# An adaLN retention block on one core: first weights in two transfers, zero matmuls behind the first transposes, the last unit finished by tile, and all five instruction orders written anew

**Profile.** How to read it: one execution, slowest core, us unless ns; L and a number is a source line. 1 busy time by engine, 2 the same in 40 slices (tenths; PEclk the granted TensorE clock), 3 DMA queues, 4 the chain that set the end, 5 groups by cost and what they waited for, 6 DMA issues and landing times.

```text
span 269.5 us, 5128 instructions
## 1 busy us (share of the span) xinstructions
PE 251.8 (93%) x1958; PEld 238.4 (88%) x1958; DVE 174.5 (65%) x344; ACT 121.5 (45%) x249; POOL 138.5 (51%) x160
## 2 busy tenths in 40 slices
PE   7398997899999999999989999999999999999992
PEld 7376796699899999999979999999999999899992
DVE  3389898988798557575576575677574765662311
ACT  2435954585427533744535336532454364142320
POOL 2383256249653656465253672785464439453532
PEclk9779999999999999999999999999999999999999
DMA  6999400100010011010010100010000401010001
GB/s 175 368 387 346 159 1 2 40 0 4 0 41 0 4 39 39 2 40 2 0 39 12 29 2 1 2 39 2 1 2 0 117 2 39 2 39 2 31 9 39
DMA packets 11295, 13.90 MB, mean 52 GB/s; under 512 B 1156, under 2 KB 9348, under 8 KB 11016
## 3 DMA queue, kind: packets, MB, share of 16 engines
q1 hardware_dynamic: 11272, 13.58, 15.6%
HBM read 9.64 MB, written 2.11 MB: 44 GB/s over the span
## 4 chain that ended last, share of the span: by engine, by line
PE 74%; DVE 9%; POOL 5%; issue 4%; DMA 3%; SPq 2%; ACT 2%; POOLq 0%; DVEq 0%; ACTq 0%
PE pu L312 29%; PE pacc L312 13%; PE pa L312 6%; PE pheads L312 6%; PE pb L312 3%; PE pheads L319 3%; PE pheads L413 2%; DMA raw_qkvg<-w_qkvg 2%; PE pheads L437 2%; POOL rso L808 2%; PE pacc L362 1%; PE pheads L439 1%; PE pu L362 1%; PE pstate L312 1%; PE pb L398 1%
## 5 line engine op out<-in xcount | busy, mean ns | idle before, releaser
L312 PE MATMUL pu<-h_hi,w_hi 128*128 128x256 f32 x256 | 73.6, 287 | 0.0
L312 PE MATMUL pu<-h_hi,w_lo 128*128 128x256 f32 x256 | 72.4, 283 | 0.0
L312 PE MATMUL pu<-h_lo,w_hi 128*128 128x256 f32 x256 | 72.4, 283 | 0.0
L848 POOL TENSOR_TENSOR hid_lo<-hid,hid_hi 128x512 fp32r<-128x512 f32 x32 | 43.2, 1351 | 34.0 <-ACT hid_hi L795 33.8
L312 PEld LDWEIGHTS pu<-h_hi,w_hi 128*128 128x128 f32 x256 | 49.1, 192 | 0.4
L312 PEld LDWEIGHTS pu<-h_lo,w_hi 128*128 128x128 f32 x256 | 49.1, 192 | 0.0
L312 PEld LDWEIGHTS pu<-h_hi,w_lo 128*128 128x128 f32 x256 | 49.1, 192 | 0.0
L312 PE MATMUL pacc<-w_hi,hid_hi 128*128 128x256 f32 x128 | 37.4, 292 | 0.7 <-POOL hid_lo L848 0.7
L790 ACT ACTIVATE silu<-pu 128x512 f32<-128x512 f32 x32 | 18.9, 592 | 39.4 <-PE pu L312 39.1
L312 PE MATMUL pacc<-w_lo,hid_hi 128*128 128x256 f32 x128 | 36.2, 283 | 0.0
L312 PE MATMUL pacc<-w_hi,hid_lo 128*128 128x256 f32 x128 | 36.2, 283 | 0.0
(11 more groups left out here) (126 smaller groups left out, 611.8 us busy)
## 6 DMA issues: line engine op xcount, KB each, us to landing
raw<-w SPq DMA_DIRECT2D x4, 512.0 KB, 10.8
out<-xres SPq DMA_DIRECT2D x8, 256.0 KB, 2.2
qb<-qkt SPq DMA_DIRECT2D x28, 64.0 KB, 2.0
xres<-x SPq DMA_DIRECT2D x1, 1536.0 KB, 13.6
raw_w<-w SPq DMA_DIRECT2D x1, 1024.0 KB, 8.0
wmod_sb<-wmod SPq DMA_DIRECT2D x1, 1024.0 KB, 9.6
gates<-gate_dram SPq DMA_DIRECT2D x1, 1024.0 KB
xres<-x SPq DMA_DIRECT2D x2, 256.0 KB, 4.3
```

The lines of the kernel that those rows point to most:

```text
L312: mm = pe.matmul(ps, a, c, start=start and n == 0, stop=stop and n == len(ops) - 1, skip_group_check=True)
L848: pool.tensor_tensor(hid_lo[:, k % 2], hid32[:, k % 2], hid_hi[:, k % 2].bitcast(F32), ALU.subtract).then_inc(p_hid.sem, 1)
```

**Timings so far.**

- median of 3 runs: 271.81 us (271.38 to 272.1)
- the profiled execution: its own time, its span: 271.29 us, 269.5 us
- PE busy: 251.8 us (93%)
- DVE, POOL, ACT busy: 174.5, 138.5, 121.5 us
- bytes read and written in HBM: 9.64 and 2.11 MB

**Reference program.**

```
sa, ca, ga, sb, cb, gb = silu(c) @ wmod            # six rows of 256 per batch
ga, gb = sign * max(abs, 0.25)
h = layernorm(x) * (1 + ca) + sa
q, k = rope(h @ Wq.T), rope(h @ Wk.T); v = h @ Wv.T; g = silu(h @ Wg.T)
o = retention over chunks of 64 with decay gamma per head: causal part + state S
x = x + ga * ((o * rsqrt(mean(o*o) + eps) * gnorm) * g) @ Wo.T
h = layernorm(x) * (1 + cb) + sb
x = x + gb * (fwht(silu(h @ W1.T) * (h @ W3.T)) @ W2.T)
```

**Patch.** Four things change. The first transfer of `wmod` becomes two of 256 KB, each with a semaphore of its own, and `cols` waits for each half where it uses it. `WARM` falls to 18, and 16 more zero matmuls (`FILL`) stand behind the transposes of unit 0. For the last unit, `hid.3` makes its low part on DVE instead of POOL; `down` writes the second tile to another bank, its last piece does all of the first tile before the second; and `out` works by tile: DVE scales both, POOL adds the first, DVE adds the second, SP stores each by itself. Last, the whole table `ORDERS` is new on all five engines.

```diff
-WARM = 22
+WARM, FILL = 18, 16
...
     "SP": steps(
-        "0:rows 1:qb 2:qb 3:qb 0:out 4:qb 1:out 5:qb 6:qb 7:qb 2:out ...
+        "0:rows 1:qb 2:qb 3:qb 4:qb 5:qb 0:out 1:out 6:qb 7:qb 2:out ...
     "PE": steps(
-        "0:cols 0:ht 0:vg 0:qk 0:vg.1 0:rows 0:cols.1 0:qkt 0:had 0:had.1 1:ht ...
+        "0:cols 0:ht 0:qk 0:vg 0:qkt 0:vg.1 0:rows 0:sc 1:ht 0:cols.1 0:st 0:o ...
...
-            sp.dma_start(wmod_sb[:, :, 0:2 * D], wmod[:, :, 0:2 * D]).then_inc(in_mod1.sem, 16)
+            for i in range(2):
+                sp.dma_start(wmod_sb[:, :, i * D:(i + 1) * D], wmod[:, :, i * D:(i + 1) * D]).then_inc(in_mod1[i].sem, 16)
...
+                elif kind == "out" and u == LAST:
+                    for j, done in ((0, (p_out, LAST + 1)), (1, (d_xend, 1))):
+                        sp.wait_ge(done[0].sem, done[1])
+                        sp.dma_start(out[u // 2, par * UT + j * P:par * UT + (j + 1) * P], xres[:, u, j]
+                                     ).then_inc(stored.sem, 16)
...
+            def keep_clock(count):
+                for n in range(count):
+                    pe.matmul(pacc[:, 0:2 * P], p_hi[:, 0, 0], p_hi[:, 0, 0:2].rearrange("p h i -> p (h i)"), start=True,
+                              stop=True, skip_group_check=True)
...
                     transposed(pa, xn1, t_ht)
+                    if u == 0:
+                        keep_clock(FILL)
...
+                    if (u, k) == (LAST, 3):
+                        pe.wait_ge(d_hend.sem, 1)
+                        blocks_of = [(n, j) for j in range(2) for n in range(2)]
...
+                        if (u, k, n, j) == (LAST, 3, 1, 0):
+                            mm.then_inc(t_end.sem, 1)
...
+                elif kind == "hid" and (u, k) == (LAST, 3):
+                    dve.wait_ge(a_hid.sem, a_hid.after(u, k))
+                    split(d_hend, hid_lo[:, k % 2], hid32[:, k % 2], hid_hi[:, k % 2])
+                elif kind == "out" and u == LAST:
+                    dve.wait_ge(p_out.sem, p_out.after(u - 1))
+                    for j, done in ((0, (t_end, 1)), (1, (t_d, t_d.after(u, 3)))):
+                        dve.wait_ge(done[0].sem, done[1])
+                        dve.tensor_tensor(fin[:, j], down_bank(u, j), gates[:, b, 1], ALU.mult
+                                          ).then_inc(d_end.sem, 1)
+                    dve.wait_ge(d_end.sem, 2)
+                    dve.tensor_tensor(xres[:, u, 1], xres[:, u, 1], fin[:, 1], ALU.add).then_inc(d_xend.sem, 1)
...
+                elif kind == "out" and u == LAST:
+                    pool.wait_ge(d_end.sem, 1)
+                    pool.tensor_tensor(xres[:, u, 0], xres[:, u, 0], fin[:, 0], ALU.add).then_inc(p_out.sem, 1)
```

More of the change, by code:

```diff
@@ L18 @@
 UT = 2 * P
+LAST = UNITS - 1
 GROUPS = QK // DK
@@ L51 @@
     "SP": steps(
-        "0:rows 1:qb 2:qb 3:qb 0:out 4:qb 1:out 5:qb 6:qb 7:qb 2:out 3:out 4:out 5:out 6:out 7:out"),
+        "0:rows 1:qb 2:qb 3:qb 4:qb 5:qb 0:out 1:out 6:qb 7:qb 2:out 3:out 4:out 5:out 6:out 7:out"),
     "PE": steps(
[11 rows of a table removed]
-    "DVE": steps(
[16 rows of a table removed]
-    "ACT": steps(
[12 rows of a table removed]
-    "POOL": steps(
[7 rows of a table removed]
[12 rows of a table added]
+    "DVE": steps(
[16 rows of a table added]
+    "ACT": steps(
[12 rows of a table added]
+    "POOL": steps(
[7 rows of a table added]
 }
@@ L201, in adaln_block_kernel @@
         in_x0 = [sem(f"in_x{u}") for u in range(2)]
-        in_xr, in_c, in_id, in_cst, in_mod1, in_mod2, in_wqk, in_wvg, in_wo, in_w2, in_gn = (
-            sem("in_" + n) for n in "xr c id cst mod1 mod2 wqk wvg wo w2 gn".split())
+        in_xr, in_c, in_id, in_cst, in_mod2, in_wqk, in_wvg, in_wo, in_w2, in_gn = (
+            sem("in_" + n) for n in "xr c id cst mod2 wqk wvg wo w2 gn".split())
+        in_mod1 = [sem(f"in_mod1_{i}") for i in range(2)]
         in_trig = [sem(f"in_trig{i}") for i in range(2)]
@@ L227, in adaln_block_kernel @@
         d_fin, p_out = sem("d_fin"), sem("p_out")
+        t_end, d_end, d_xend, d_hend = (sem(n) for n in "t_end d_end d_xend d_hend".split())
         def tile_of(u, k):
@@ L240, in states_through, with down_bank @@
             return states(u, 0) + 2 - u % 2
+        def down_bank(u, j):
+            return pd[:, 0:D] if u == LAST and j else pacc[:, j * D:(j + 1) * D]
         def heads(columns):
@@ L299, in _ @@
             run(sp, ORDERS["SP"], step)
-            sp.wait_ge(stored.sem, stored.after(UNITS - 1, 15))
+            sp.wait_ge(stored.sem, stored.after(UNITS, 15))
         @block.tensor
         def _(pe):
+            def keep_clock(count):
+                for n in range(count):
+                    pe.matmul(pacc[:, 0:2 * P], p_hi[:, 0, 0], p_hi[:, 0, 0:2].rearrange("p h i -> p (h i)"), start=True,
+                              stop=True, skip_group_check=True)
             pe.wait_ge(p_warm.sem, 1)
-            for n in range(WARM):
-                pe.matmul(pacc[:, 0:2 * P], p_hi[:, 0, 0], p_hi[:, 0, 0:2].rearrange("p h i -> p (h i)"), start=True,
-                          stop=True, skip_group_check=True)
+            keep_clock(WARM)
             def three(ps, parts, start=True, stop=True):
@@ L331, in step @@
                         pe.wait_ge(d_cols.sem, 1)
-                    pe.wait_ge((in_mod1, in_mod2)[k].sem, 16)
+                        pe.wait_ge(in_mod2.sem, 16)
                     col = 2 * k * KC * B
                     for part in ((SA, CA), (SB, CB))[k]:
+                        if k == 0:
+                            pe.wait_ge(in_mod1[part].sem, 16)
                         for h in range(KC):
@@ L477, in step @@
                             pe.wait_ge(d_fin.sem, d_fin.after(u - 1))
+                            if u == LAST:
+                                pe.wait_ge(d_br.sem, d_br.after(u))
                         else:
                             pe.wait_ge(d_w2.sem, 4)
-                    pe.wait_ge(p_hid.sem, p_hid.after(u, k))
-                    for n in range(2):
-                        for j in range(2):
-                            of = slice(n * UT + j * P, n * UT + (j + 1) * P)
-                            mm = three(pacc[:, j * D:(j + 1) * D],
-                                       [((hid_hi[:, k % 2, of], hid_lo[:, k % 2, of]),
-                                         (w2_hi[:, 2 * k + n], w2_lo[:, 2 * k + n]))],
-                                       start=(k == 0 and n == 0 and j == 0), stop=(k == 3 and n == 1))
+                    if (u, k) == (LAST, 3):
+                        pe.wait_ge(d_hend.sem, 1)
+                    else:
+                        pe.wait_ge(p_hid.sem, p_hid.after(u, k))
+                    if (u, k) == (LAST, 3):
+                        blocks_of = [(n, j) for j in range(2) for n in range(2)]
+                    else:
+                        blocks_of = [(n, j) for n in range(2) for j in range(2)]
+                    for n, j in blocks_of:
+                        of = slice(n * UT + j * P, n * UT + (j + 1) * P)
+                        mm = three(down_bank(u, j),
+                                   [((hid_hi[:, k % 2, of], hid_lo[:, k % 2, of]),
+                                     (w2_hi[:, 2 * k + n], w2_lo[:, 2 * k + n]))],
+                                   start=(k == 0 and n == 0 and (j == 0 or u == LAST)), stop=(k == 3 and n == 1))
+                        if (u, k, n, j) == (LAST, 3, 1, 0):
+                            mm.then_inc(t_end.sem, 1)
                     mm.then_inc(t_d.sem, 1)
@@ L845, in step @@
                     inverse_root(mv2[:, u, :, 1], ve2[:, u], rs2[:, u], 1.0, EPS, p_ve2, p_rs2, p_ve2.after(u))
-                elif kind == "hid":
+                elif kind == "hid" and (u, k) != (LAST, 3):
                     pool.wait_ge(a_hid.sem, a_hid.after(u, k))
```

**After the run.** The edit saved 1.1% of the run time.

On the same chip the kernel before ran in 272.10 us (median of 11 runs) and the changed one in 269.34 us (median of 11, 268.16 to 276.12). The ratio is 0.9889, with a 95% interval of 0.9864 to 0.9914: faster, by 2.8 us between the medians and 3.0 us by the ratio. In a second set of runs the same kernel gave 0.9889 again (0.9853 to 0.9924). The prediction had said 266.7 us in a range of 263.2 to 269.7.

A forecast was written before the change was run, and what follows sets the result against it. PE bounds the kernel, busy 93% of the span, so time is won only where it idles or runs at half clock. Front 3.0, middle 0, end 1.75 make 4.75 us: 266.7 us, range 263.2 to 269.7.

The forecast's parts named there:

- The end, 1.75: Last unit's end: last step 0.6 us sooner, store issued at about 265.2 instead of 266.93; gain 1.75 us, bounds 1.3 to 2.1.
- The middle, 0 in bounds of 1.2 either way: Long stretch behind the first `up`, where PE has 2.6 us idle: costed at zero, 1.2 us either way.
- the rival that ended on the slower side: `norm2` slowed beside POOL makes PE wait at `h2t` in every unit: 272.7 us; chance of slower 0.05.
- The front, 3.0: Everything up to unit 0's first `up`, at 47.3 instead of 54.95 less 4.7 moved: gain 3.0 us, bounds 0 to 5.0.
- the front gives nothing: Rival: waits of unit 0 eat what the start wins, only the end is left: 269.7 us; chance 0.13.
- the start: Ahead of the layer's first matmul: `qk` begins at 11.0 instead of 13.64, 2.6 us sooner, bounds 10.4 to 12.0.
- The wait at `1:sc`: Unit 1's scores: PE was to stand idle 1.9 us, waiting for the queries.
- four `qb` copies of 0.42 to 19.7: Unit 0, ahead of the scores: four DVE copies of 0.42 us end at 19.7, scores begin at 20.3.
- nothing that I can see: Loads behind the split `wmod` transfer: each issued up to 0.71 us later, claimed to cost nothing.
- 1.0 for DVE operations slowed beside POOL: Between unit 0's scores and first `up`: a lump of 1.0 us added for slowed DVE operations.
- the forecast's own case: Likeliest case: 266.7 us, spanning 265.2 to 268.2, granted clock 1.00 from the first `qk`; chance 0.42.
- the clock still falls: Rival: PE stands again from 12.5 to 13.5, `qk` and `vg` run at 1.2 GHz: 267.7 us; chance 0.17.

The follow-up runs named there:

- the kernel with the end alone: The kernel before with only the last unit's end by tile; old orders and loads, 22 warm matmuls, no others: ratio 0.9935.
- the repeat: The changed kernel unaltered, run once more on another chip for its profile: 269.94 us.
- warm22: The changed kernel with 22 zero matmuls ahead of the columns instead of 18: ratio 0.9887.
- the two base profiles: Profiles of warm22 and of a second measurement of the same kernel: ratios 0.9887 and 0.9855.
- the norms changed: The kernel with subtractions, plus the 16 operations of the first LayerNorm's norms written in two-operand form: ratio 0.9846.
- with subtractions: The kernel of warm22 with the four VectorE copies into `qb` replaced by subtractions with an operand in PSUM: ratio 0.9836.
- GpSimd held: The kernel of warm22 with GpSimd's sums for W2 waiting for the four `qb` copies, ACT's use of them moved behind its `sc` steps: ratio 0.9850.
- the base: Second measurement of the kernel of warm22, on the same chip as the first: ratio 0.9855.
- all waits of the start filled: The kernel of warm22 with 34 more zero matmuls in PE's waits of unit 0: ratio 0.9915.

**Why the prediction was right, and where its sum was wrong.**

The sign, the range and two of the three terms held; the total was 3.0 by the ratio where 4.75 were forecast. That the range held owes something to luck: the largest term gave nothing, and without the middle's gain, which had been put at zero, the time would have been near 270.5, outside the range.

- **The end, 1.75:** measured alone, 1.77 (0.7 to 2.8). Low part on VectorE, scaling by tile and the second store's issue all stood where the prediction put them (2.7 us behind the last step's start, 2.7 forecast).
- **The middle, 0 in bounds of 1.2 either way:** a gain near the upper bound. Without the wait for the last low part, which the end already counts, PE's idle time there is 1.93 us before and in the kernel with the end alone, and 0.77 in the repeat and in warm22: 1.2 us. No wait at `3:h2t` and none at the scores of unit 7; the rival that ended on the slower side was not seen.
- **The front, 3.0:** this step failed. What the ratio leaves for it is 3.0 - 1.8 - 1.2, about nothing. The rival "the front gives nothing" had the place right, and its 269.7 lies nearest to the 269.34 measured. One of the prediction's own signs of being wrong came too: a first `up` behind 50.3 (51.13, 50.49 and 51.44 in the repeat and the two base profiles).

Within the front, the start was right: `qk` was forecast at 11.0 and stood at 11.39 in the repeat and 11.13 in warm22, the columns were to end at 7.6 (7.4), the 16 zero matmuls at full clock at 10.0 (9.8). The wait at `1:sc` was right too (1.9 forecast, 1.83).

The first mis-sized term is **"four `qb` copies of 0.42 to 19.7"**: they ended at 22.69. Of that delay 2.0 us are the copies' own (3.63 for 1.65). The other 1.0 stands ahead of them, 0.7 of it along GpSimd: its subtraction for the value and gate weights ended at 14.36 (13.4 forecast), since ACT's copy of them waited for its load until 10.85 (10.0 forecast). So the later issue of the loads, which was to cost "nothing that I can see", had a price here. The last 0.3 is the norm of unit 1 beside GpSimd (2.56), behind which the low part stood until 18.35. The prediction did carry "1.0 for DVE operations slowed beside POOL", but put it behind the scores as a lump and costed the copies as if POOL stood idle, though its own walk had POOL's sums at that time. Experiments that take GpSimd away, or give the copies an operand in PSUM, bring the scores back to within 0.7 us of the forecast distance (1.1 with the norms changed too).

The second part is the clock, which the forecast's own case had at 1.00 "from there". In the repeat PE goes from the `rows` matmuls straight into the scores: at the low level they took it from 20.88 to 23.53, at full clock (with subtractions, 19.80 to 21.62) 1.8 us, by which the scores would have waited for the copies until about 22.8. Of the 3.2 us by which the scores are late the low clock has 0.7.

From scores to `up` 27.6 us passed instead of 27.0, and that this is near is luck. PE was busy for 24.6 of them, where 22.1 were forecast: 23.2 is what the same stretch took at full clock with subtractions (21.62 to 47.78), so the work was priced 1.0 too low, and the low clock at 29 to 33 cost another 1.4. Against that PE stood idle for 3.0 us where 4.9 had been put, the lump of 1.0 included. Here the prediction's sum is wrong in itself: the waits that it lists (1.5, 0.6, 0.3 and 1.9) make 4.3 and not 3.9. Nor does its upper bound of 5.0 for the front follow from what it leaves out: 3.0, the 1.0 and the 1.9 make 5.9.

The rival "the clock still falls" had the mechanism, but put it ahead of `vg`, where the zero matmuls held it in the repeat. The one profile with scores nearly on time and a clock of 1.00 took 36.1 us from `qk` to `up`, near the forecast's 36.3 (0.7 more up to the scores, 0.8 less from there), so in that profile the two parts together account for the front. In the times they don't: with the copies' delay removed, the ratio fell by 0.0005 (GpSimd held) and 0.0009 (subtractions and norms) beside the base on the same chip. Where GpSimd was held, what was won ahead of the scores came back as waits and low clock behind them; with subtractions the low clock came behind the first `up`.

What stays open: where the clock falls the second time, and why. It fell at 29 in the repeat, at 31 with all waits of the start filled, at 25 with GpSimd held, at 27 with the norms changed, and with subtractions not until 48.6, behind the wait at `1:sc`. These are single profiles, the runs of one kernel differ by 2 to 3 us, and the same front had seven and 14 us of low clock in two of them (before, end alone). So it is shown that the copies made the scores late, and only argued that copies and clock are why the time fell short; with intervals of some 0.4% on either side, a worth of the copies of up to about 1 us can't be excluded. Nor is it shown that the front's part is zero: it is a difference of ratios, each with an interval of 0.25 to 0.4% on either side.

**What to carry to other kernels.**

When work moves to a new time, price each VectorE operation by what GpSimd does at that time: here a copy from SBUF waited for whole GpSimd operations, the norms from SBUF were stretched in either form, and an operation whose other operand was in PSUM kept its time. Parts of a change that aim at the same stretch (loads, filler matmuls, orders) are better not priced one by one: here two of them showed little alone. Two executions of the same code can differ in where the clock falls, so a profile or two don't price a change of 1 us. A gain ahead of a stretch with several resources is only a gain when the next wait and the clock behind it are walked too.

**What had not been expected of the hardware.**

A VectorE copy of 0.29 us took up to 1.27 us beside GpSimd, always to the end of GpSimd's operation, while GpSimd's 1.32 us stayed as they were; I had reckoned with a slowdown by a share, as the earlier trace rows suggest for `h_lo` (1.36 for 0.69). And the granted clock fell to the 1.2 GHz level at 31 also in the kernel with filled waits, where PE had been busy for 15.7 of the 16.9 us before (14.15 to 31.00) at a granted clock of 1.00; in the repeat it fell at 19 behind 9.4 us in which PE was busy for 4.6.
